# A graph network on one core: a typed attention pass made shallower, its meeting with the next pass rebuilt, filler products split, byte rows for one-hots, TensorE run ahead of three node stages

**Trace summary.** One profiled execution on the slowest core, in us unless ns is written; L12 is line 12 of the kernel. 1 busy time (PEld: TensorE's weight loads), 2 busy tenths in 40 slices (PEclk: granted clock), 3 DMA queues, 4 the chain that ended last, 5 costly groups with the idle time before them and its releaser, 6 DMA issues.

```text
span 4789.0 us, 84208 instructions
## 1 busy us (share of the span) xinstructions
PE 3045.6 (64%) x20404; PEld 2683.3 (56%) x20405; DVE 2695.7 (56%) x8095; ACT 719.8 (15%) x1742; POOL 2802.6 (59%) x2911
## 2 busy tenths in 40 slices
PE   0000098886777767777664547767776888677776
PEld 0000088885666656666453336546665788566665
DVE  5200088886444444444667966646766566755553
ACT  1000022222111111111210035410000000411111
POOL 2777767774777747777067777047776000077772
PEclk9999999997555555555765579975555899878886
DMA  6333256664323232233386267276666343033332
GB/s 225 77 94 76 75 156 162 159 159 84 91 79 79 79 62 79 79 79 81 84 219 174 85 181 189 70 204 186 187 186 155 112 127 104 18 92 92 92 92 43
DMA packets 619627, 558.51 MB, mean 117 GB/s; under 512 B 234011, under 2 KB 516216, under 8 KB 619384
## 3 DMA queue, kind: packets, MB, share of 16 engines
q0 software_dynamic: 99328, 211.51, 19.3%
q1 hardware_dynamic: 384440, 225.57, 16.4%
q10 hardware_dynamic: 135744, 120.11, 9.2%
HBM read 414.92 MB, written 141.96 MB: 116 GB/s over the span
## 4 chain that ended last, share of the span: by engine, by line
POOL 41%; issue 21%; PE 18%; DVE 9%; DMA 8%; SPq 1%; DVEq 1%; ACT 1%; POOLq 0%; ACTq 0%
POOL ring L821 28%; POOL arena L851 7%; POOL slot_records L807 5%; PE ps L2283 3%; PE ps L2128 3%; PE ps L2150 2%; DMA oh<-slot_rows 2%; DMA arena<-in_edge_attr 2%; DMA ring<-table_gine,idx 2%; DVE arena L867 1%; PE ps L2085 1%; PE ps L2284 1%; DVE oh L867 1%; SPq L612 1%; PE ps L2246 1%
## 5 line engine op out<-in xcount | busy, mean ns | idle before, releaser
L821 POOL DMA_INDIRECT ring<-table_gine,idx x1248 | 1177.6, 944 | 494.5 <-issue 373.4
L821 POOL DMA_INDIRECT ring<-table_msg,idx x416 | 395.6, 951 | 624.0 <-DMA table_msg<-arena 497.5
L867 DVE TENSOR_TENSOR mraw<-ps,ring 128x512 f32<-128x512 f32 x416 | 287.2, 690 | 700.4 <-DMA ring<-table_gine,idx 471.3
L1990 PE MATMUL ps<-oh,msg 128*128 128x128 f32 x1664 | 421.0, 433 | 275.3 <-DVE HA L867 200.5
L867 DVE TENSOR_TENSOR HA<-HA,ps 128x128 f32 (+1 forms) x1664 | 474.5, 285 | 178.1 <-DVE HA L867 149.1
L851 POOL DMA_INDIRECT arena<-table_keys_values,idx x416 | 394.2, 948 | 305.9 <-DVEq L188 175.7
L1957 PE MATMUL ps<-wt,ear 65*128 65x128 f32 x2496 | 515.8, 375 | 83.9 <-DVE mraw L867 66.9
L1990 PEld LDWEIGHTS ps<-oh,msg 128*128 128x128 f32 x1664 | 362.6, 321 | 333.3 <-DVE HA L867 305.5
L1957 PEld LDWEIGHTS ps<-wt,ear 65*128 65x128 f32 x2496 | 477.6, 284 | 104.2 <-DVE mraw L867 71.2
L807 POOL DMA_INDIRECT slot_records<-arena,slotr x400 | 384.9, 962 | 210.0 <-issue 123.5
L842 POOL DMA_INDIRECT HA<-table_rel,idx x320 | 348.9, 1090 | 244.1 <-DMA table_rel<-arena 146.9
(11 more groups left out here) (383 smaller groups left out, 6185.9 us busy)
## 6 DMA issues: line engine op xcount, KB each, us to landing
ear<-edge_attr_T SPq DMA_DIRECT2D x312, 128.0 KB
ear<-slot_rows ACTq DMA_DIRECT2D x312, 128.0 KB
oh<-slot_rows ACTq DMA_DIRECT2D x104, 256.0 KB, 5.6
slot_values<-arena SPq DMA_DIRECT2D x104, 256.0 KB
ring<-slot_values SPq DMA_DIRECT2D x104, 256.0 KB, 3.1
slot_records<-msg SPq DMA_DIRECT2D x32, 650.0 KB, 11.5
arena<-slot_records SPq DMA_DIRECT2D x104, 200.0 KB
edge_attr_T<-arena ACTq DMA_DIRECT2D x104, 192.0 KB
```

The costliest lines, as they stand in the source:

```text
L821: pool.indirect_dma_start(out=ring[:, k % 4, j, 0:width], out_offset=None, in_=table[:, :], in_offset=bass.IndirectOffsetOnAxis(ap=idx[:, ...
L867: return V.tensor_tensor(o, x, y, op)
L1990: ins = M.matmul(ps[:, 4 + t.s4, j * P:(j + 1) * P], msg[:, t.s4, j, 0:D], oh[:, t.s4, j, :], start=True, stop=True)
```

**Old kernel.**

| | us |
|---|---|
| time, median of 3 runs (lowest, highest) | 4788.01 (4786.70, 4799.82) |
| profiled execution: its time | 4790.7 |
| profiled execution: its span | 4789.0 |

**Reference program.**

```python
edge_index = jnp.stack([src, dst])
h = relu(layernorm(x)); x = x + gine(h, edge_index, edge_attr_64)          # three message layers
h = relu(layernorm(x)); x = x + relational_attention(h, edge_index, edge_type_5)
h = relu(layernorm(x)); x = x + typed_attention(h, edge_index, edge_type_5, node_type_3)
h = relu(layernorm(x)); x = x + messages(h, edge_index, edge_attr_32)

def typed_attention(...):                       # 8 heads of 16 features
    q_dst, k_src = Q[dst], K[src]               # node rows by node type
    kt = k_src turned by W_edge[edge_type]
    scores = (q_dst * kt).sum(-1) / sqrt(16) * mu[:, edge_type].T
    smax = segment_max(scores, dst)
    ex = exp(scores - smax[dst])
    w = ex / (segment_sum(ex, dst)[dst] + 1e-10)
    agg = segment_sum(V[src] * w[..., None], dst)
    ...                                         # output product, norm, feed-forward, norm
```

**Modification.** The first typed pass has its stages at lags up to 6 instead of 9, and on TensorE in another order. Its reset rows are read by ScalarE's queue instead of SyncE's. Ahead of the meeting, the first four value batches and row batches of the second pass are loaded, six of seven banks are cleared, and six products run that nothing reads; the filler ahead of the second pass goes from 28 products to 14. In the second typed pass the 9 fillers behind the sums become 5 behind the sums and 4 behind the lookups, in the relational attention 3 become 2 and 1. The relational lookups and the relational attention compare with rows of bytes instead of bfloat16, which VectorE makes and SyncE stores during the second message layer. Ten products that nothing reads run after the edges of the second and third message layers and of the last layer.

```diff
         slotrow = dram("slot_rows", [2, NT, P], BF16)
+        slotrow8 = dram("slot_byte_rows", [2, NT, P], U8)
         vals = dram("slot_values", [NB, P, B * D])
...
         keyR = T[1][0:GT, 512:1024]
+        row8 = T[1][0:GT, 1024:1280].bitcast(U8).rearrange("p (w g s) -> p w g s", w=2, g=NG4)
+        padded = T[1][0:GT, 1280:1792].rearrange("p (g s) -> p g s", g=NG4)
         relw = aren[:, 4 * NPAD:4 * NPAD + 2 * NREL * D]
...
         FD = aren[:, 0:2 * NREL * NT].rearrange("p (c t) -> p c t", t=NT)
-        srow = oh[:, :, :, :].rearrange("p a b d -> p (a b d)").bitcast(BF16).rearrange("p (s w c) -> p s w c", s=4, w=2)
+        srow = oh[:, 0:2].rearrange("p a b d -> p (a b d)").bitcast(U8).rearrange("p (s w c) -> p s w c", s=4, w=2)
         ohb = oh[:, 0:2].rearrange("p a b d -> p (a b d)").bitcast(BF16).rearrange("p (s j d) -> p s j d", s=4, j=B)
...
         drow = ear[:, :, :].rearrange("p a c -> p (a c)").bitcast(BF16).rearrange("p (s c) -> p s c", s=4)
+        drow8 = ear[:, 0, :].bitcast(U8).rearrange("p (s c) -> p s c", s=4)
         junk = msg[:, 0:2].rearrange("p h j w -> p h j w")[:, :, :, 0:NCODE]
...
                     sp.wait_ge(dve_made, ends_set)
+                    for q in range(2):
+                        sp.dma_start(slotrow8.rearrange("w (g p) s -> p w g s", g=NG4)[:, q], row8[:, q]).then_inc(rowsd_out, 16)
                     for g in range(NG4):
...
                 if l == 1:
-                    sp.wait_ge(rowsd_out, 16 * (2 + NG4))
+                    sp.wait_ge(rowsd_out, 16 * (4 + NG4))
 
...
 
-            def resets_of(k):
-                if k >= 4:
-                    sp.wait_ge(qm["scanned"], k - 3)
-                sp.dma_start(rz[:, k % 4], resets[k * B:(k + 1) * B].rearrange("t h s -> (t h) s")).then_inc(resets_in[k % 4], 16)
-            for k in range(4):
-                resets_of(k)
             for k in range(NB):
-                if k >= 8:
-                    resets_of(k - 4)
                 sp.wait_ge(qm.gath[k % 4], 16 * B * (k // 4 + 1))
...
                 sp.dma_start(vals[k].rearrange("p (j d) -> p j d", j=B), kvring[:, k % 4, :, D:2 * D]).then_inc(values_out[k % 4], 16)
-            for k in range(NB - 4, NB):
-                resets_of(k)
-            join.to("tr_zero")
-            for k in range(NB):
+            sp.wait_ge(qm["node"], NB)
+
+            def values_back(k):
                 sp.wait_ge(values_out[k % 4], 16 * (k // 4 + 1))
...
                 sp.dma_start(ring[:, k % 4, :, 0:D], vals[k].rearrange("p (j d) -> p j d", j=B)).then_inc(values_in[k % 4], 16)
+            for k in range(4):
+                values_back(k)
+            join.to("tr_zero")
+            for k in range(4, NB):
+                values_back(k)
             landed()
...
                 ch(V.tensor_scalar(RSD, NED[:, :, 0:P], -4 * BIG, None, ALU.mult))
+                ch(V.tensor_scalar(row8[:, 0], row16[:, 0], 0.0, None, ALU.add))
+                ch(V.tensor_scalar(padded, row16[:, 1], 0.0, 256.0, ALU.is_lt, ALU.mult))
+                ch(tt(padded, padded, row16[:, 1], ALU.add))
+                ch(V.tensor_scalar(row8[:, 1], padded, 0.0, None, ALU.add))
                 dve.sem_inc(dve_made, 1)
...
                     dve.wait_ge(qa["node"], t.n - 1)
-                V.tensor_scalar(oT[:, t.h, 0], drow[:, t.s4], iota_p, None, ALU.is_equal).then_inc(qa["onehotT"], 1)
+                V.tensor_scalar(oT[:, t.h, 0], drow8[:, t.s4], iota_p, None, ALU.is_equal).then_inc(qa["onehotT"], 1)
 
...
 
-            run(dve, [(3, tr_score), (9, acc_max(NHEAD)), (5, scan_max), (1, max_dst_onehots), (6, end_onehots)])
+            run(dve, [(3, tr_score), (6, acc_max(NHEAD)), (4, scan_max), (1, max_dst_onehots), (4, end_onehots)])
             dve.wait_ge(qm["acc"], NB * B)
...
                     act.wait_ge(ql["onehotT"], t.n - 3)
-                act.dma_start(srow[:, t.s4], slotrow[:, bass.ds(t.k * B, B), :].rearrange("w t s -> w (t s)").unsqueeze(0)
+                act.dma_start(srow[:, t.s4], slotrow8[:, bass.ds(t.k * B, B), :].rearrange("w t s -> w (t s)").unsqueeze(0)
                               .to_broadcast([P, 2, B * P])).then_inc(srin[t.s4], 16)
...
                     act.wait_ge(qa["onehotT"], t.n - 3)
-                act.dma_start(drow[:, t.s4], slotrow[1:2, bass.ds(t.k * B, B), :].rearrange("w t s -> w (t s)")
+                act.dma_start(drow8[:, t.s4], slotrow8[1:2, bass.ds(t.k * B, B), :].rearrange("w t s -> w (t s)")
                               .to_broadcast([P, B * P])).then_inc(drin[t.s4], 16)
...
                               .to_broadcast([P, B * P])).then_inc(drin[t.s4], 16)
-            run(act, [(7, picked), (0, max_rows_in)])
+            def resets_of(t):
+                if t.late(4):
+                    act.wait_ge(qm["scanned"], t.n - 3)
+                act.dma_start(rz[:, t.s4], resets[bass.ds(t.k * B, B)].rearrange("t h s -> (t h) s")).then_inc(resets_in[t.s4], 16)
+            run(act, [(0, max_rows_in), (4, picked), (1, resets_of)])
+            act.wait_ge(qm["onehotT"], NB)
+            for k in range(4):
+                act.dma_start(drow[:, k], slotrow[1:2, k * B:(k + 1) * B, :].rearrange("w t s -> w (t s)").to_broadcast([P, B * P])).then_inc(drin[k], 16)
             join.to("tr_zero")
...
             def tr_rows_in(t):
+                if isinstance(t.k, int) and t.k < 4:
+                    return
                 if t.late(4):
...
 
+            wide_b = iota_b[:, :].unsqueeze(1).to_broadcast([P, 4, P])
+
+            def warm_up(bank, n):
+                for _ in range(n):
+                    M.matmul(ps[:, bank, :].rearrange("p (j d) -> p j d", j=4), iota_b[:, :], wide_b, start=True, stop=True)
+
             for l in range(3):
...
                     run(pe, [(2, sums_T), (0, edge_terms)], l)
+                    warm_up(3, 10)
                 pe.wait_ge(qg["acc"], NB * B * (l + 1))
...
 
+            def busy_after(n, w):
+                return lambda t: keep_busy(n, w)
+
             def att_lookups(t):
...
                 ins.then_inc(qa["sums"], 1)
-                keep_busy(3, 368)
+                keep_busy(2, 368)
             keep_busy(14, 368)
-            run(pe, [(8, att_sums), (3, att_lookups)], tail=STAY)
+            run(pe, [(8, att_sums), (3, att_lookups), (8, busy_after(1, 368))], tail=STAY)
             for z in range(7):
...
             join.to("tr_values")
-            run(pe, [(8, max_sums), (2, max_lookups), (4, turn_scores), (6, turn_maxima)])
+            run(pe, [(5, max_sums), (2, max_lookups), (4, turn_maxima), (3, turn_scores)])
+            pe.wait_ge(qm["scores"], NB)
+            pe.wait_ge(qm["scanned"], NB)
+            for _ in range(6):
+                M.matmul(ps[:, 2, :].rearrange("p (j d) -> p j d", j=4), iota_b[:, :], iota_b[:, :].unsqueeze(1).to_broadcast([P, 4, P]), start=True, stop=True)
+            pe.wait_ge(qm["picked"], NB)
+            pe.wait_ge(qm["onehot"], NB)
+            for z in range(6):
+                M.matmul(ps[:, z, :], zero_b, any_b, start=True, stop=False)
             join.to("tr_zero")
-            for z in range(7):
-                M.matmul(ps[:, z, :], zero_b, any_b, start=True, stop=False)
+            M.matmul(ps[:, 6, :], zero_b, any_b, start=True, stop=False)
 
...
                 ins.then_inc(qt["sums"], 1)
-                keep_busy(9, 176)
-            keep_busy(28, 176)
-            run(pe, [(6, tr_into), (3, tr_lookups)])
+                keep_busy(5, 176)
+            keep_busy(14, 176)
+            run(pe, [(6, tr_into), (3, tr_lookups), (6, busy_after(4, 176))])
             for z in range(7):
...
             run(pe, [(4, sums(qp, D + 1, pair(D + 1))), (2, nd_mp)])
+            warm_up(0, 10)
             pe.wait_ge(qp["acc"], NB * B)
```

**Predicted.** GpSimd's gathers were taken to pace the first typed pass, with TensorE nearly full in the second. The terms 25 + 24 + 5 - 4 made 50 us less, 4738 us, range 4700 to 4775.

**Outcome.** Faster: a run takes 1.0% less time than it did.

| | before | after |
|---|---|---|
| time, median (lowest, highest) of 5 runs of each | 4799.82 us (4786.70, 4806.41) | 4748.23 us (4742.01, 4754.41) |
| ratio, with its 95% interval | 1 | 0.9897 (0.9874 to 0.9921) |
| span of the profiled execution | 4789.0 us | 4752.7 us |

The kernel became faster by 1.03%, 49 us of 4799.82 by the ratio; the interval reaches from 38 to 60 us. The two profiled executions lie 36.3 us apart, a little less than that interval: the one of before (4790.7 us) was 9 us faster than its median, the one of after (4754.41 us) 6 us slower. The three runs ahead of the prediction are among the five of before.

A forecast was written before the change was run, and what follows sets the result against it.

The forecast's parts named there:

- The drain: First typed pass after its last gather: reset rows already there, deepest lag 9 to 6, about half of 31 us goes: 16 us.
- Behind the meeting: Between the typed passes: early clearing and half the fillers 4 us, loaded batches with TensorE running perhaps 5 more.
- The split fillers: Second typed pass: four fillers cover most of the 0.39 us gap before the sums, 0.23 us in 104 batches, 24 us.
- The lookups: Relational lookups: bytes remove 35.1 us of row waits, slower VectorE one-hots cost 10 to 38 us; called even.
- The strongest rival: Lookups: reading bytes costs VectorE about 1.25 us for 1024, adding some 78 us; time about 4816 us; slower 0.07.
- The relational attention: Relational attention: one moved filler and its smaller row transfers give 5 us.
- Making the byte rows: Ahead of the second message layer: making byte rows costs 4 us.
- The warm-ups: Ten-product warm-ups: about pay for themselves.

**Why the forecast of the time was right and its largest step wrong.**

The forecast was 4738 us from a sum of 50 us less; the change measured 4748.23 us, 49 us less by the ratio. That it came out is luck. Of 54 us that the forecast counted on, at the meeting and in the two passes with split fillers, the traces show 13; two parts that it called even brought 23; and some 13 of the 49 us lie in no stage of the two profiled executions, which are single runs out of a spread of 20 us before and 12 us after.

**The main cause.** Three parts made the kernel faster, by the traces: the meeting of the two typed passes (15.8 us shorter), the relational lookups (15.3 us shorter) and the warm-ups, ten products that nobody reads, ahead of node stages (5.6 us at the end, about 2 us in the third message layer). The split of the fillers, products that nobody reads in the second typed pass, was to give 24 us and gave 3. Each part was also put alone into the kernel before, and its stage became shorter there too: the stretch across the meeting by 12 to 17 us, the lookups by 9 to 12, the last stage by 8.4. The meeting with its pass gave a ratio of 0.9982 (0.9959 to 1.0004), byte rows 1.0001 (0.9972 to 1.0030), warm-ups 0.9974 (0.9950 to 0.9999), the split 0.9981 (0.9959 to 1.0004). They add up to 0.62% less with a wide margin, beside the 1.03% of the whole; only the warm-ups are clear of no change by themselves, and barely, so the sizes of the parts rest on the traces.

**The drain (forecast 16 us).** Right in its mechanism, too large. The drain is what the first typed pass still does behind its last gather, up to the clearing of PSUM's banks; the rows that reset its maxima were to be there already, and half of 31 us was to go. From the end of the last gather's instruction to the clearing it took 33.4 us before and 22.7 us after: 10.7 us. The 31 us were misread: the transfer that lands at 3693.53 us is a gather of the last batch but one. The last gather of all was issued at 3690.52 us, and the store of its values, which waits for it, at 3699.77 us (timeline of before):

```profile
3690.52 0.94 POOL L851 DMA_INDIRECT arena<-table_keys_values,idx  x1 [0.30 <-issue]
...
3699.77 0.54 SPq L749 DMA_DIRECT2D slot_values<-arena  x1
```

So 25.1 us of drain were left behind the data, up to 3724.85. After the change the last gather lands at 3683.73 us (3671.91 and 11.82 us) and the clearing behind the meeting comes at 3695.58: 11.9 us, or half, as the forecast had it. Of these 13 us some 2.6 are lost again, as the last gather took 11.8 us to land instead of 9.2. How much each of the shallower lags, the moved rows and the work ahead of the meeting gave is not separated. With the lags alone it was 29.8 us from the end of the last gather's instruction to the clearing, instead of 33.4. The forecast also said that the lags matter only in the drain, and that is wrong. The lags alone, with the reset rows still behind the value stores on SyncE's queue, made the kernel 1.66% slower (1.30% to 2.02%): by the trace the rows then landed only about when they were due, and the gathers of the pass took 603 instead of 524 us. With the same lags and the rows on ScalarE's queue they took 522. The forecast treated the move of the rows as the removal of one 4.89 us transfer; it is what makes the shallow pipeline possible.

**Behind the meeting (forecast 4 us for clearing and fillers, 5 us for loaded batches and a running TensorE).** Clearing and fillers took 6.7 us before and 1.6 us after, 5 us where 4 were forecast. The other 5 us did not come: from the end of the fillers to the first sums it took 4.5 us before (3731.51 to 3736.03) and 4.4 us after (3697.14 to 3701.54), so batches loaded ahead of the meeting shortened nothing there. The clock did rise behind the six products ahead of the meeting, but it fell again before the first sums, in a stretch in which TensorE was busy for 1.21 of 4.10 us (windows of after):

```profile
3688.00:3694.00 6.00, 5.67 (x20) 3.38 (x21) 3.25 (x19) 0.20 (x1) 0.00 (x0) 0.50 0.58 170
3694.00:3697.40 3.40, 2.90 (x25) 1.69 (x23) 2.13 (x7) 0.91 (x1) 0.00 (x0) 1.00 0.03 11
3697.40:3701.50 4.10, 1.21 (x8) 0.82 (x8) 2.85 (x10) 0.84 (x3) 0.00 (x0) 0.50 0.32 78
3701.50:3713.00 11.50, 11.46 (x67) 11.46 (x68) 5.73 (x14) 0.69 (x3) 0.00 (x0) 0.50 0.37 99
```

Before, without these products, it had risen and fallen there too, from 3730.6 to 3734.0 us. From the first sums it then was at half for 30 us after the change, and for 15 us before it. The pass as a whole came out 1.9 us longer, although its pace at full clock was a little higher.

**The split fillers (forecast 24 us in the second typed pass).** This is the step that failed. In each batch TensorE stands idle for 0.39 us before the sums. The forecast took this gap for time that other products could cover, since no gap showed before the lookups, which stand behind fillers. With four of the nine fillers moved in front of it the gap was still 0.34 us in each batch, and a turn at full clock went from 3.09 to 3.06 us, 3 us in 104 turns (9.36 and 9.45 products a us). Only that is shown: moving products in front of a gap marked "issue" did not close it. What sets the turn at full clock stays open; with fillers half as wide the clock stayed at half, so that run could not tell.

**The lookups (forecast even).** Mis-sized. Here the rows of slot numbers became bytes, so that they load faster and VectorE's one-hots, compared from them, become slower. One-hots from bytes were put at 0.6 to 0.87 us and take 0.77 us, against 0.50 us from bfloat16, so VectorE's price was right. The gain was set too low. In a batch VectorE's idle time ahead of the one-hots fell by 0.29 us (27.8 us in 88 batches to 2.6 us in 87), and that ahead of the picks, which take one of 125 columns for each edge, by 0.07 us (31.7 to 25.1 us), while its busy time rose by 0.22 us (140.50 us to 157.78 us): 0.14 us in each of 104 batches, 14 us. With byte rows alone the stage lost 9 to 12 us, in the whole change 15; that difference was not traced to a part. VectorE's groups and the windows in the steady part of the lookups, 2380 to 2580 us before and 2378 to 2564 us after:

```profile
L1207 DVE SCALAR_TENSOR_TENSOR msg<-iota_n,score,ps 128x125 f32<-128x125 f32 x351 | 101.2, 343 | 31.7 <-PE ps L2086 28.5 <-issue 2.9
...
L1200 DVE TENSOR_SCALAR ohT<-oh,pcol 128x1024 bf16<-128x1024 bf16 x88 | 44.4, 504 | 27.8 <-DMA oh<-slot_rows 27.4
...
2380.00:2580.00 200.00, 135.07 (x1463) 116.98 (x1461) 140.50 (x789) 28.60 (x116) 122.47 (x127) 0.63 0.83 222
```

```profile
L1213 DVE SCALAR_TENSOR_TENSOR msg<-iota_n,score,ps 128x125 f32<-128x125 f32 x344 | 98.3, 343 | 25.1 <-PE ps L2108 23.6 <-issue 0.4
...
L1206 DVE TENSOR_SCALAR ohT<-oh,pcol 128x1024 bf16<-128x1024 uint8 x87 | 67.2, 773 | 2.6 <-DMA oh<-slot_byte_rows 2.4
...
2378.00:2564.00 186.00, 132.33 (x1434) 115.18 (x1431) 157.78 (x775) 27.94 (x115) 121.17 (x112) 0.62 0.58 165
```

The one-hots' line lost its wait and its busy time grew; the picks (the first line) kept their 343 ns, and the DMA share fell from 0.83 to 0.58. The Trainium skill, in "DVE: opcode table, instruction layouts, handler registers and perf-mode slots", section Perf-mode slots, lets a one-source operation run at four elements a cycle only when source and destination both have two bytes; 504 and 769 ns for the same 1024 elements agree with that. The one-hots of the relational attention, of 512 elements, take 368 and 495 ns, so 512 elements more cost 136 ns from bfloat16 and 274 ns from bytes. The strongest rival, that reading bytes would cost 1.25 us for 1024 elements, is refuted by the 769 ns.

**The relational attention (forecast 5 us for one moved filler and smaller row loads).** Nothing came: 258.9 and 259.6 us. Its one-hots from bytes take 495 instead of 368 ns, but VectorE has room there, 57.5 us of waits for TensorE. With the fillers split alone, its stretch from the first filler to the last took 253.5 us, against 257.2 before and 257.9 in the whole change; one trace does not show whether that is the split.

**Making the byte rows (forecast 4 us, in the second message layer).** About right: that layer took 572.7 us with byte rows alone and 567.4 to 569.7 us without. With warm-ups in both, the difference was smaller: 568.1 us in the whole change and 566.9 with warm-ups alone.

**The warm-ups (forecast to pay for themselves).** Missed. Ahead of the message layers' products they about do: in the second layer ten products of some 3 us and then 5.37 us for the products themselves, instead of 7.26 us. At the end they raise the clock and keep it up for 9 us, and a pair of sums in the loop of node blocks starts every 0.42 us instead of every 0.72 us in that time. From the last sums of the last layer to the end of the span it took 67.0 us in each of six traces without warm-ups, 61.5 us after and 58.6 us with warm-ups alone. The windows show it, after first and then before:

```profile
4691.00:4704.50 13.50, 13.09 (x66) 9.45 (x67) 3.23 (x11) 1.95 (x4) 0.00 (x0) 0.88 0.00 0
4704.50:4752.00 47.50, 26.96 (x80) 18.62 (x78) 20.52 (x71) 9.70 (x30) 0.00 (x0) 0.50 0.11 34
```

```profile
4722.00:4735.00 13.00, 10.77 (x38) 8.23 (x38) 3.02 (x9) 1.46 (x3) 0.00 (x0) 0.50 0.00 0
4735.00:4789.00 54.00, 33.14 (x97) 23.22 (x97) 20.71 (x71) 10.30 (x31) 0.00 (x0) 0.50 0.10 30
```

The forecast looked only at what ten products cost where they stand, and not at the stage behind them, which had run at half clock throughout.

**What to carry to other kernels.**

A gap on an engine that the trace marks as issue is not free room: try to move one product into it and read the gap again before counting on it. Before a pipeline's lags are cut, look whether every queue still delivers in time: here the loads that shared a queue with a store that waits were what failed. Before reading a drain off a chain of waits, check that its first piece is the last piece of work. Smaller operands are worth weighing where a stage waits for transfers, even where the engine that reads them becomes slower; add up work and waits of that engine per batch, before and after.

**What the runs showed of the hardware.**

The clock of TensorE did not rise at a fixed time. At the start of the second typed pass, with the same 176-column fillers, nine a batch, it rose to full for the rest of the pass 5.5 us after the first sums with the first typed pass and the meeting changed alone, 15 us before, 21 us with byte rows alone, 26 us with warm-ups alone, 30 us in the whole change, 53 us with the split alone and 84 us with the lags alone; from the first sums until then TensorE was busy without a gap. In five of these seven, all but the first and the one with byte rows, it had been up once already, shortly before the first sums, and had fallen again. The last windows at half and the first at full clock with the split alone:

```profile
3774.00:3786.00 12.00, 12.00 (x78) 12.00 (x78) 5.11 (x14) 0.69 (x3) 0.00 (x0) 0.50 0.29 87
3786.00:3798.00 12.00, 12.00 (x92) 12.00 (x92) 5.42 (x16) 0.58 (x3) 0.00 (x0) 0.63 0.27 78
3798.00:3810.00 12.00, 10.48 (x114) 9.65 (x113) 7.95 (x20) 0.88 (x5) 0.00 (x0) 1.00 0.45 130
```

With all nine fillers behind the sums a batch took 4.84 us at half and 3.09 us at full clock, so by estimate 84 us instead of 5.5 cost some 28 us (78 us times one less 3.09/4.84); measured from its first sums to its last filler, the pass took 351.2 us with the lags alone and 321.9 us with the first typed pass and the meeting changed alone, 29 us apart. Runs of one kernel spread with the clock: among 25 runs of the kernel before on one chip the fastest (4792.07 us) had a mean granted clock of 0.743 and the slowest (4840.98 us) 0.733. This spread hides parts of 3 to 10 us in the time; only their stages show them.

The Trainium skill, in "TensorE: Matmul & The Clock Gate", section Part 1: The HAM clock gate, says that the throttled state is the default and that activity releases it. That the node stage at the end starts at 0.50 without warm-ups and at 0.88 with them agrees. In the run with fillers of 88 columns TensorE was busy 50.00 of 50 us in the profile and its clock stayed at 0.50 for over 400 us; there the measurement decides: that activity did not release the throttle.
